# Idle products of ones on TensorE in the first part of a conditioned mixer and attention kernel

## The chip, the cores and the metric

One Trainium2 chip, all 8 cores. Each core runs the same program on its own 16 of the 128 sequences, with the whole set of weights, and nothing passes between cores. The metric is the device time in microseconds of the slowest core, as a median of runs.

## The reference

Two layers follow each other on x, of 128 sequences by 64 tokens by 256 features, with a condition of 256 features for each sequence.

The first layer makes its own weights from the condition:

```
h = gelu(layernorm(cond) @ W1 + b1)
w = h @ W2 + b2                      # 256 -> 8192
a1, b1_, a2, b2_ = split(w, 4)       # each 256 x rank 8, one set per sequence
y = gelu((x @ a1) @ b1_.T)
x = x + (y @ a2) @ b2_.T
```

The second is a transformer block with FiLM, in which scale and shift come from the condition:

```
h = film(rmsnorm(x), cond, film1)
Q, K, V = h @ q_w + q_b, h @ k_w + k_b, h @ v_w + v_b
x = x + softmax(Q K.T / 16) V @ proj_w + proj_b       # within each sequence
h = film(rmsnorm(x), cond, film2)
x = x + gelu(h @ mlp_w1 + mlp_b1) @ mlp_w2 + mlp_b2
```

All of it is float32.

## The kernel before

Each engine has a program written out by hand, in an order of its own, and waits on semaphores. Features lie on the partitions; a core's 1024 tokens are four chunks of 256 columns.

**The stream.** SyncE issues all loads on one queue, in the order of use: the pieces of the conditioner's large matrix W2 (8.4 MB) with the condition, the small vectors (the head, which also holds W1) and x among them, then the first FiLM weights, the query and key weights (qk_sb), the value and output weights, then the MLP's weights and the second FiLM's. W2 is cut into four quarters (a1, b1_, a2, b2_), and the first three into four pieces of 512 KB each.

**The conditioner on TensorE.** The condition is normalized by VectorE and ScalarE and turned by two small transposes (line 919). The first layer is eight products (line 941). Then the biases of the first two quarters are set (line 930), the constant of the scores is computed (line 1219), and each quarter is made by `factor` (line 989): per piece, a wait for its transfer and four products of 32 columns of hidden values with 256 columns of weights, which the profile counts as eight instructions. After a quarter, ScalarE copies it out; `a_transpose` (line 1016) or `order_b` (line 1036) turns it; `to_rank` (line 1029) multiplies x, or the gelu, into the rank, and `from_rank` (line 1044) comes back from it. The last quarter is done by halves (lines 1003, 1053, 1064), and the FiLM rows of the second layer (line 1077) are made between them.

**What follows.** `score_weights` (line 950) fuses the query and key weights into one matrix and needs qk_sb; the norm of the first chunk, keys, values, scores and the MLP follow it on TensorE in a fixed order to the end.

**Idle products.** `keep_busy(n)` already stands in the kernel before, at three places of the last quarter (line 1211). It multiplies a 128 x 128 matrix of ones with itself into a part of PSUM that nobody reads; the profile counts two instructions for each product. The part overlaps the column of the score constant, so a wait for `const_done`, which VectorE raises when it has read that column, stands ahead of the first use. The ones are set by GpSimd early in the program (line 425).

The order at the end of TensorE's program, in the part concerned:

```
factor_open(0); factor_open(1); ...        # hidden layer is ahead of these
(score constant, then the four pieces of quarter 0)
a_transpose(0)
to_rank(0)
factor_open(2)
(four pieces of quarter 1)
order_b()
factor(2, 0, 0); from_rank(); factor(2, 0, 1); factor(2, 1, 0)
factor_open(3); factor(2, 1, 1); a_transpose(1)
```

Of the kernel before, what the change touches and what calls it, by code (L numbers as in the profile page):

```python
# [27 lines left out]
P = 128  # L28
# [25 lines left out]
def build_program(nc):  # L54
# [21 lines left out]
    with ctx:  # L76
        def sb(name, shape, dt=F32):
            return ctx.enter_context(nc.sbuf_tensor(name, shape, dt))

        def sem(name):  # L80
            return ctx.enter_context(nc.semaphore(name))
# [4 lines left out]
        def w2c_sb(m):  # L86
            return stream[:, m, :].rearrange("p (k o g d) -> p k o g d", k=KT, o=2, g=R // 2)
# [3 lines left out]
        def last_rows(h, k, odd=None):  # L91
            at = (h * KT + k) * R * P
            if odd is None:
                return stream[:, 3, at:at + R * P]
            return stream[:, 3, at + odd * R * P // 2:at + (odd + 1) * R * P // 2]
# [44 lines left out]
        ones_f = sb("ones_f", [P, P])  # L140
# [63 lines left out]
        ps_q = [ctx.enter_context(nc.psum_tensor(f"ps_q{n}", [P, BANK], F32)) for n in range(UR)]  # L204
# [40 lines left out]
        memset_done = sem("memset_done")  # L245
# [20 lines left out]
        const_done = sem("const_done")  # L266
# [64 lines left out]
        def rows_of(c):  # L331

            return slice(c * P // NCH, (c + 1) * P // NCH)
# [36 lines left out]
        @block.sync  # L370
        def _(sp):
            for m in range(3):
                for k in range(KT):
                    for odd in range(2):
                        sp.dma_start(w2c_sb(m)[:, k, odd].rearrange("p g d -> p (g d)"),  # L375
                                     w2c_d[m, k, odd]).then_inc(w2c_in[m][k][odd], 16)
                        if (m, k, odd) == (0, 0, 0):
                            sp.dma_start(cond_sb[:, :], cond_d).then_inc(cond_in, 16)
                            sp.dma_start(head_sb[:, :], rows_d).then_inc(head_in, 16)
                            sp.dma_start(b2_sb[:, :, :], b2_d).then_inc(b2_in, 16)  # L380
                if m == 0:
                    sp.dma_start(x_t[:, :, :, :], x_d).then_inc(x_in, 16)
            for n in range(3):
                sp.dma_start(last_rows(n // KT, n % KT), w2c_pairs_d[n]).then_inc(pairs_in[n], 16)
            for odd in range(2):
                sp.dma_start(last_rows(KT - 1, KT - 1, odd), w2c_ends_d[odd]).then_inc(ends_in[odd], 16)
            sp.dma_start(film_raw[0][:, :, :], film_d[0]).then_inc(film_in[0], 16)
            sp.dma_start(qk_sb[:, :, :, :], qk_d).then_inc(qk_in, 16)
            sp.dma_start(vp_in_sb[:, :, :, :], vp_d).then_inc(vp_in, 16)
            sp.wait_ge(factor_mm, 1)  # L390
            sp.dma_start(w1_raw, w1_d).then_inc(w1_in, 16)
            sp.dma_start(film_raw[1][:, :, :], film_d[1]).then_inc(film_in[1], 16)
            sp.dma_start(w2_raw, w2_d).then_inc(w2_in, 16)
            for p in range(NP):
                for d in range(KT):
                    if (p, d) == (NP - 1, KT - 1):
                        for h in range(PC):
                            sp.wait_ge(out_done, KT * p + d + h + 1)
                            sp.dma_start(out_d[p, d][:, h * C:(h + 1) * C],
                                         out_sb[p][d][:, h * C:(h + 1) * C]).then_inc(out_stored, 16)  # L400
                    else:
                        sp.wait_ge(out_done, KT * p + d + 1)
                        sp.dma_start(out_d[p, d], out_sb[p][d]).then_inc(out_stored, 16)
            sp.wait_ge(out_stored, 16 * (NP * KT + PC - 1))
# [501 lines left out]

        @block.tensor
        def _(pe):
            def three(outp, w_hi, w_lo, r_hi, r_lo, start=True, stop=True):

                pe.matmul(outp, w_hi, r_hi, start=start, stop=False)  # L911
                pe.matmul(outp, w_lo, r_hi, start=False, stop=False)  # L912
                return pe.matmul(outp, w_hi, r_lo, start=False, stop=stop)  # L913

            pe.wait_ge(ident_made, 1)
            pe.wait_ge(cond_step, 3)
            for k in range(KT):
                last = pe.transpose(cond_ps[:, k * B:(k + 1) * B], cond_n[:, k * P:(k + 1) * P], ident[0:B, 0:B])  # L919
            last.then_inc(cond_turned, 1)  # L920

            def factor_open(m):

                if m < 2:
                    pe.wait_ge(sel_made, 1)
                    pe.wait_ge(b2_in, 16)
                else:
                    pe.wait_ge(factor_out, m - 1)
                if m < 3:
                    pe.matmul(factor_ps[m], sel[:, :], b2_sb[:, m, :], start=True, stop=False)  # L930
                else:
                    for h in range(KT):
                        pe.matmul(last_ps[h], sel[:, :], b2_sb[:, m, h * P:(h + 1) * P],
                                  start=True, stop=False)
# [4 lines left out]
            for j in range(KT):  # L939
                for k in range(KT):  # L940
                    last = pe.matmul(hidden_ps[:, j * B:(j + 1) * B], w1c_sb[:, k, j * P:(j + 1) * P], ln_t[:, k, :],
                                     start=(k == 0), stop=(k == KT - 1))
# [40 lines left out]
            def factor(m, k, odd):  # L983

                pe.wait_ge(w2c_in[m][k][odd], 16)
                ends = k == KT - 1 and odd == 1
                for g in range(R // 2):
                    last = pe.matmul(factor_ps[m][32 * g:32 * g + 32, :], hid[:, k, odd, :], w2c_sb(m)[:, k, odd, g, :],  # L989
                                     start=False, stop=ends)  # L990
                if ends:
                    last.then_inc(factor_mm, 1)
# [15 lines left out]
            def a_transpose(n):  # L1008

                pe.wait_ge(factor_out, 2 * n + 1)  # L1010
                if n == 0:
                    pe.wait_ge(order_made, 1)
                else:
                    pe.wait_ge(gz_done, 1)
                for k in range(KT):
                    last = pe.transpose(turned_ps[n][:, k * P:(k + 1) * P], a_rows[n][:, k * P:(k + 1) * P], chunk_order[:, :])  # L1016
                last.then_inc(a_turned, 1)

            def to_rank(n):

                pe.wait_ge(a_done, n + 1)
                if n == 0:
                    pe.wait_ge(x_in, 16)
                else:
                    pe.wait_ge(gz_done, NCH)
                for k in range(KT):
                    for c in range(NCH):
                        source = x_t[:, c, k, :] if n == 0 else gz[c][:, k, :]
                        last = pe.matmul(y_ps[rows_of(c), :], a_sb[n][:, k, rows_of(c)], source,
                                         start=(k == 0), stop=(k == KT - 1))  # L1030
                last.then_inc(y_mm, 1)

            def order_b():

                pe.wait_ge(factor_out, 2)
                pe.matmul(ordered_ps, chunk_order[:, :], b_rows[:, :], start=True, stop=True).then_inc(b_ordered, 1)

            def from_rank():

                pe.wait_ge(b_done, 1)  # L1040
                pe.wait_ge(y_done, 1)
                for d in range(KT):
                    for c in range(NCH):
                        last = pe.matmul(half(ps_c[c], d), b_sb[0][rows_of(c), d * P:(d + 1) * P], y_sb[0][rows_of(c), :],  # L1044
                                         start=True, stop=True)
                last.then_inc(z_mm[0], 1)
# [158 lines left out]
                                     gelu_lo[:, n % UR, rows], start=(n == tiles[0]), stop=(n == tiles[1]))  # L1205
                    last.then_inc(tail_mm, 1)

            def keep_busy(n):

                for _ in range(n):  # L1210
                    pe.matmul(ps_q[0][:, 0:P], ones_f[:, :], ones_f[:, :], start=True, stop=True)

            factor_open(0)
            factor_open(1)
            pe.wait_ge(hid_done, 2 * KT)
# [5 lines left out]
            for k in range(KT):  # L1221
                for odd in range(2):
                    factor(0, k, odd)
            a_transpose(0)
            to_rank(0)
            factor_open(2)
            for k in range(KT):
                for odd in range(2):
                    factor(1, k, odd)
            order_b()  # L1230
            factor(2, 0, 0)
            from_rank()
            factor(2, 0, 1)
            factor(2, 1, 0)
            factor_open(3)
            factor(2, 1, 1)
            a_transpose(1)
            pe.wait_ge(const_done, 1)
            keep_busy(2)
            last_factor(0, 0)  # L1240
            to_rank(1)
# [130 lines left out]
```

## Time and profile before

| | us |
|---|---|
| median of 3 runs | 122.36 (122.05 to 123.81) |
| the profiled execution | 122.77 |
| its longest span (core 6 and core 7) | 121.0 |
| its shortest span (core 4) | 119.0 |
| TensorE busy in that span | 104.0 (86%) |
| VectorE, ScalarE, GpSimd busy | 65.9, 56.4, 12.9 |

The span of a core runs from its first to its last instruction. The profile's times count from the start of the span of the core that they belong to.
### The profile page before, as it was taken

What the parts mean: (1) busy time and instruction counts of PE and PEld (TensorE: products, weight loads), DVE (VectorE), ACT (ScalarE), POOL (GpSimd) and SP (SyncE); (2) the same over time, 40 slices, a digit from 0 to 9 for tenths busy, and PEclk for the clock granted to TensorE, in tenths of its full rate; (3) what the DMA queues carried; (4) which work ended last, traced back from release to release, by engine and by line L of the source; (5) the groups of instructions that cost most, each with busy time, mean ns of one, the idle gap of its engine ahead of it and who ended that gap; (6) DMA issues with size and microseconds to landing.
All of it is one profiled execution on the core that took longest, in us unless ns stands there. A gap on an engine that the chain in (4) does not pass through costs nothing.

```text
span 121.0 us, 2055 instructions; the slowest of 8 cores (119.0 to 121.0 us)
## 1 busy us (share of the span) xinstructions
PE 104.0 (86%) x774; PEld 78.4 (65%) x774; DVE 65.9 (55%) x149; ACT 56.4 (47%) x122; POOL 12.9 (11%) x28
## 2 busy tenths in 40 slices
PE   0049968499889997999999799999999999999890
PEld 0047523144566755999987788788888888888580
DVE  0162011000114789999899999785398468302861
ACT  4052010014622498878887549787993055002400
POOL 7000000000003292000044000240000000000000
PEclk9999999955899999999999999999999999999999
DMA  2999999999999992000000000000000130000004
GB/s 60 291 264 303 316 356 299 340 320 356 322 326 324 324 336 104 5 3 0 5 0 0 0 0 0 5 0 0 0 0 0 50 129 3 0 0 0 0 0 173
DMA packets 4377, 15.17 MB, mean 125 GB/s; under 512 B 504, under 2 KB 776, under 8 KB 3984
## 3 DMA queue, kind: packets, MB, share of 16 engines
q1 hardware_dynamic: 4368, 15.04, 38.8%
q8 instruction: 6, 0.10, 0.3%
q14 instruction: 3, 0.02, 0.1%
HBM read 13.99 MB, written 1.05 MB: 124 GB/s over the span
## 4 chain that ended last, share of the span: by engine, by line
PE 66%; DMA 14%; DVE 9%; SPq 4%; ACT 2%; issue 2%; DVEq 0%
DMA stream<-cond_w 14%; PE ps_q L911 7%; PE ps_q L912 7%; PE ps_q L913 7%; PE ps_c L911 6%; PE ps_c L912 6%; PE ps_c L913 6%; PE ps_c L1106 4%; DVE stream L723 4%; PE ps_q L989 3%; SPq L375 3%; PE ps_c L1153 2%; DVE stream L720 2%; PE ps_q L1003 2%; PE ps_c L1044 2%
## 5 line engine op out<-in xcount | busy, mean ns | idle before, releaser
L554 ACT ACTIVATE x_sb<-ps_q,head_sb 128x512 f32<-128x512 f32 x16 | 11.0, 689 | 16.5 <-PE ps_q L913 16.5
L794 DVE TENSOR_TENSOR gelu_lo<-x_sb,gelu_hi 128x512 fp32r<-128x512 f32 x16 | 11.8, 739 | 3.7 <-ACT x_sb L554 2.9
L911 PE MATMUL ps_c<-gelu_hi,w_hi 128*128 128x512 f32 (+1 forms) x34 | 12.9, 380 | 0.7 <-DVE gelu_lo L794 0.7
L437 POOL TENSOR_TENSOR stream<-stream,film_sb 128x512 f32<-128x512 f32 x8 | 9.6, 1214 | 32.7 <-DVE stream L784 30.4
L911 PE MATMUL ps_q<-h_hi,w_hi 128*128 128x512 f32 x32 | 13.0, 405 | 0.0
L912 PE MATMUL ps_c<-gelu_hi,w_lo 128*128 128x512 f32 (+1 forms) x34 | 12.8, 377 | 0.0
L913 PE MATMUL ps_c<-gelu_lo,w_hi 128*128 128x512 f32 (+1 forms) x34 | 12.8, 377 | 0.0
L912 PE MATMUL ps_q<-h_hi,w_lo 128*128 128x512 f32 x32 | 12.5, 390 | 0.0
L913 PE MATMUL ps_q<-h_lo,w_hi 128*128 128x512 f32 x32 | 12.5, 390 | 0.0
L989 PE MATMUL ps_q<-stream,hid 128*32 128x256 f32 x96 | 9.6, 531 | 2.0 <-DMA stream<-cond_w 2.0
L677 DVE COPY a_sb<-ps_c 128x256 f32<-128x256 f32 x2 | 0.8, 424 | 17.9 <-PE ps_c L1016 17.9
L791 DVE CAST gelu_hi<-x_sb 128x512 fp32r<-128x512 f32 x8 | 3.4, 428 | 9.1 <-ACT x_sb L554 7.6
L911 PEld LDWEIGHTS ps_c<-gelu_hi,w_hi 128*128 128x128 f32 x34 | 6.4, 188 | 2.3 <-DVE gelu_lo L794 1.1
L723 DVE TENSOR_TENSOR stream<-stream,film_sb 128x512 f32<-128x512 f32 x8 | 7.7, 964 | 0.3
L989 PEld LDWEIGHTS ps_q<-stream,hid 128*32 128x32 f32 x96 | 3.1, 138 | 6.8 <-issue 3.5
L720 DVE TENSOR_TENSOR stream<-stream,rstd 128x512 f32<-128x512 f32 x8 | 6.0, 752 | 2.2 <-ACT rstd L512 2.2
L913 PEld LDWEIGHTS ps_c<-gelu_lo,w_hi 128*128 128x128 f32 x34 | 6.4, 188 | 1.2
L912 PEld LDWEIGHTS ps_c<-gelu_hi,w_lo 128*128 128x128 f32 x34 | 6.4, 188 | 1.2
L911 PEld LDWEIGHTS ps_q<-h_hi,w_hi 128*128 128x128 f32 x32 | 6.0, 188 | 1.3
L913 PEld LDWEIGHTS ps_q<-h_lo,w_hi 128*128 128x128 f32 x32 | 6.0, 188 | 1.3
L912 PEld LDWEIGHTS ps_q<-h_hi,w_lo 128*128 128x128 f32 x32 | 6.0, 188 | 1.1
L919 PE MATMUL ps_q<-ident,cond_n 16*128 16x16 f32 x2 | 0.4, 258 | 6.9 <-DVE cond_n L639 6.9
(156 smaller groups left out, 208.2 us busy)
## 6 DMA issues: line engine op xcount, KB each, us to landing
stream<-cond_w SPq DMA_DIRECT2D x15, 512.0 KB, 16.6
stream<-mlp_w SPq DMA_DIRECT2D x2, 1024.0 KB, 19.8
x_sb<-x_t SPq DMA_DIRECT2D x1, 1024.0 KB, 12.6
film_raw<-film SPq DMA_DIRECT2D x2, 512.0 KB, 19.1
out_t<-gz SPq DMA_DIRECT2D x3, 256.0 KB, 2.2
stream<-cond_w SPq DMA_DIRECT2D x2, 256.0 KB, 18.6
qk_sb<-qk_t SPq DMA_DIRECT2D x1, 512.0 KB, 18.7
vp_in_sb<-v_t_proj SPq DMA_DIRECT2D x1, 512.0 KB, 20.2
```

Source lines behind the costliest of these rows:

```text
L375: sp.dma_start(w2c_sb(m)[:, k, odd].rearrange("p g d -> p (g d)"), w2c_d[m, k, odd]).then_inc(w2c_in[m][k][odd], 16)
L437: pool.tensor_tensor(per_seq(to), per_seq(x1[c]), of_film(f, 0, c), ALU.mult).then_inc(gain_done[f], 1)
L554: act.activation(gelu_f[:, n % UR, :], u_slot[n % UR][:, :], ACT.Gelu, bias=cols["mlp_b1"][:, j:j + 1]).then_inc(gelu_done, 1)
L720: dve.tensor_tensor(h, h, rstd[n][c % 2][:, :].unsqueeze(1).broadcast_to([P, KT, C]), ALU.mult).then_inc(scaled[n], 1)
L723: dve.tensor_tensor(per_seq(h), per_seq(h), of_film(n, 1, c), ALU.add).then_inc(h_done[n], 1)
L791: dve.tensor_copy(gelu_hi[:, n % UR, :], gelu_f[:, n % UR, :]).then_inc(gelu_hi_done, 1)
L794: dve.tensor_tensor(gelu_lo[:, n % UR, :], gelu_f[:, n % UR, :], f32(gelu_hi[:, n % UR, :]), ALU.subtract).then_inc(gelu_lo_done, 1)
L911: pe.matmul(outp, w_hi, r_hi, start=start, stop=False)
L912: pe.matmul(outp, w_lo, r_hi, start=False, stop=False)
L913: return pe.matmul(outp, w_hi, r_lo, start=False, stop=stop)
L989: last = pe.matmul(factor_ps[m][32 * g:32 * g + 32, :], hid[:, k, odd, :], w2c_sb(m)[:, k, odd, g, :], start=False, stop=ends)
L1106: pe.matmul(half(ps_c[c], e), g[:, k, e * P:(e + 1) * P], hi[:, k, :], start=(k == 0 and g is g_hi), stop=False)
```

## The change

`keep_busy` is defined at the head of TensorE's program instead of near its end, and is called at more places: 7 products as soon as GpSimd's seventh clearing (the ones) is done, ahead of the wait for the normalized condition; 7 between the condition's transposes and the wait for the first layer's input; 8 behind the transposes of the first quarter, ahead of the products of x; one behind each of the second quarter's four pieces; and one in the third quarter, behind its second piece. The wait for `const_done` moves from the third quarter's end to ahead of the first quarter's transposes. These are 27 products more; nothing is taken out.

```diff
+            def keep_busy(n):
+                for _ in range(n):
+                    pe.matmul(ps_q[0][:, 0:P], ones_f[:, :], ones_f[:, :], start=True, stop=True)
...
+            pe.wait_ge(memset_done, 7)
+            keep_busy(7)
             pe.wait_ge(ident_made, 1)
             pe.wait_ge(cond_step, 3)
             for k in range(KT):
                 last = pe.transpose(cond_ps[:, k * B:(k + 1) * B], ...)
             last.then_inc(cond_turned, 1)
+            keep_busy(7)
...
             for k in range(KT):
                 for odd in range(2):
                     factor(0, k, odd)
+            pe.wait_ge(const_done, 1)
             a_transpose(0)
+            keep_busy(8)
             to_rank(0)
             factor_open(2)
             for k in range(KT):
                 for odd in range(2):
                     factor(1, k, odd)
+                    keep_busy(1)
             order_b()
             factor(2, 0, 0)
             from_rank()
             factor(2, 0, 1)
+            keep_busy(1)
             factor(2, 1, 0)
             factor_open(3)
             factor(2, 1, 1)
             a_transpose(1)
-            pe.wait_ge(const_done, 1)
             keep_busy(2)
```

## Rows read from the trace of the kernel before

**Rows 1.** The list of cores: span, then mean granted clock.
```profile
core 1: 120.5 us, clock 1.000
...
core 4: 119.0 us, clock 1.000
...
core 6: 121.0 us, clock 0.972
core 7: 121.0 us, clock 0.986
```

**Rows 2.** By stretch, core 6: busy of PE to POOL, PEclk, DMA share, GB/s.
```profile
23.00:24.00 1.00, 0.64 (x8) 0.16 (x8) 0.00 (x0) 0.00 (x0) 0.00 (x0) 1.00 1.06 397
24.00:30.00 6.00, 5.56 (x42) 2.52 (x42) 0.00 (x0) 2.00 (x5) 0.00 (x0) 0.50 1.02 337
31.00:60.00 29.00, 27.48 (x315) 21.19 (x314) 20.65 (x52) 18.83 (x47) 5.73 (x8) 1.00 0.53 174
60.00:121.00 61.00, 56.60 (x318) 46.92 (x316) 40.83 (x75) 30.51 (x61) 4.93 (x4) 1.00 0.05 18
```

**Rows 3.** Order of time, TensorE, core 6: start, duration, line, tile, idle before, releaser.
```profile
12.71 3.64 PE L989 MATMUL ps_q<-stream,hid 128*32 128x256 f32 x32
...
17.96 1.07 PE L1029 MATMUL ps_c<-x_sb,a_sb 128*32 128x256 f32 x16 [0.52 <-DVE a_sb L677]
...
19.59 1.07 PE L989 MATMUL ps_q<-stream,hid 128*32 128x256 f32 x16
22.04 0.64 PE L989 MATMUL ps_q<-stream,hid 128*32 128x256 f32 x8 [1.38 <-DMA stream<-cond_w]
...
40.30 1.89 PE L950 MATMUL ps_q<-qk_sb 128*128 128x256 f32 x8
```

**Rows 4.** Order of time, TensorE, core 1.
```profile
8.11 1.89 PE L941 MATMUL ps_q<-ln_t,head_sb 128*128 128x16 f32 x8 [0.66 <-DVE ln_t L644]
...
18.22 1.94 PE L1029 MATMUL ps_c<-x_sb,a_sb 128*32 128x256 f32 x16 [0.52 <-DVE a_sb L677]
...
21.23 3.64 PE L989 MATMUL ps_q<-stream,hid 128*32 128x256 f32 x32
...
38.52 0.65 PE L1077 MATMUL ps_q<-film_raw,head_sb 128*32 128x128 f32 x16 [0.99 <-DMA film_raw<-film]
...
39.91 1.92 PE L950 MATMUL ps_q<-qk_sb 128*128 128x256 f32 x8
```

**Rows 5.** Order of time, TensorE, core 7.
```profile
6.06 0.36 PE L919 MATMUL ps_q<-ident,cond_n 16*128 16x16 f32 x2 [6.06 <-DVE cond_n L639]
8.53 1.89 PE L941 MATMUL ps_q<-ln_t,head_sb 128*128 128x16 f32 x8 [2.11 <-DVE ln_t L644]
...
29.59 0.64 PE L989 MATMUL ps_q<-stream,hid 128*32 128x256 f32 x8 [0.40 <-DMA stream<-cond_w]
...
40.16 1.89 PE L950 MATMUL ps_q<-qk_sb 128*128 128x256 f32 x8
```

**Rows 6.** Order of time, TensorE, core 4.
```profile
29.44 0.64 PE L989 MATMUL ps_q<-stream,hid 128*32 128x256 f32 x8 [0.34 <-DMA stream<-cond_w]
...
38.44 1.96 PE L950 MATMUL ps_q<-qk_sb 128*128 128x256 f32 x8
```

**Rows 7.** Tile qk_sb on core 6: its DMA's issue, and from issue to landing.
```profile
L388 SPq DMA_DIRECT2D qk_sb<-qk_t x1: 635/635/635, 20.5 to 20.5; - x1
...
DMA to landing us min/median/max: 18.7/18.7/18.7
```

**Rows 8.** Chain of work that ended last, core 6: start, us, what.
```profile
32.88 0.45 PE ps_q L1211 x4
```

**Rows 9.** Order of time, TensorE, core 3.
```profile
30.45 1.01 PE L1211 MATMUL ps_q<-ones_f 128*128 128x128 f32 x4
31.39 1.08 PE L1003 MATMUL ps_q<-stream,hid 128*32 128x128 f32 x16
```

**Rows 10.** Order of time, GpSimd, core 6.
```profile
2.72 0.19 POOL L425 MEMSET ones_f<- 128x128 f32 x1
```

More of the change, by code:

```diff
@@ L1206, in last_downs @@
                     last.then_inc(tail_mm, 1)
-            def keep_busy(n):
-                for _ in range(n):
-                    pe.matmul(ps_q[0][:, 0:P], ones_f[:, :], ones_f[:, :], start=True, stop=True)
             factor_open(0)
```

## The prediction, made before the changed kernel was run

> **What bounds the kernel now.** I read the list of cores first, then the granted clock in stretches, then TensorE's instructions in order of time on several cores, and last the landing of single transfers. All eight cores run the same program on different batches, and the time is that of the slowest. The slowest, 6 and 7, took 121.0 us, core 1 took 120.5 at a full mean clock, core 4 took 119.0 [rows 1]. The profiled execution took 122.77 us, 1.77 more than its longest span.
>
> The reader should see two different lags there. The first is a clock that falls. On core 6 the granted clock is 1.00 from 23 to 24 us, then 0.50 from 24 to 30, which is the lower of its two levels (1.2 and 2.4 GHz), and 1.00 again from 31 to 60 [rows 2]. Before it fell, TensorE had waited 1.38 us for a piece of the conditioner's weights [rows 3]. Core 7 has a shorter one (mean clock 0.986 [rows 1]). A second thing stands only in the durations: the 32 products of the first quarter take 3.64 us although the clock column says 1.00, and 16 products of the same line take 1.07 us at 19.59 [rows 3]. So every core starts at the lower level, unmarked. Core 6 has left it by 17.96, where 16 products of x take 1.07 us; on core 1 the same 16 take 1.94 us and the whole second quarter still takes 3.64 [rows 3, 4].
>
> The second lag is the stream of weights. The DMA engines' share is about 1.0 through these stretches [rows 2], and TensorE's next stage can't begin before its operands land. Core 1, with no fall at all, waits 0.99 us for the first FiLM weights and starts the score weights (line 950) at 39.91 [rows 4]. Everything behind is then a fixed distance: end of span less start of line 950 is 80.6 us on core 1, 80.7 on core 6, 80.8 on core 7, 80.6 on core 4 [rows 1, 3 to 6]. So an edit ahead of line 950 is worth what it moves that start on the worst core, and no more. Core 6 starts it at 40.30, while its operand, issued at 20.5, landed 18.7 us later, at 39.2 [rows 3, 7]: there 1.1 us are TensorE's own lateness. Core 7 took its last piece of the third quarter from the stream at 29.59 and reached line 950 10.6 us later; core 4 took it at 29.44 and needed 9.0 us [rows 5, 6]. So core 7 lost 1.6 us behind the stream.
>
> **The change part by part.** It adds 27 products of ones and moves one wait. It removes nothing and no transfer is issued differently. One product is two instructions. At full clock four instructions hold the chain for 0.45 us, so one product is 0.22 us [rows 8]. At the lower level, on core 3, four instructions start at 30.45 and the next line at 31.39, so one is 0.47 us [rows 9].
>
> *Seven ahead of the transposes.* They wait for the seventh clearing by GpSimd, that of the ones, which ends at 2.9 us [rows 10]. At the lower level they take 7 x 0.47 = 3.3 us and end near 6.2; the transposes start at 6.06 on core 7, among the earliest, and wait there for the normalized condition. Cost 0 to 0.2 us; on core 7 the first layer then waits another 2.11 us for its own input, so I take 0 [rows 5].
>
> *Seven ahead of the first layer.* They take 1.55 us at full clock or 3.3 at the lower. The wait that they fill is 0.66 us on core 1 [rows 4] and 2.11 on core 7 [rows 5]. The layer starts later by 0.9 us (full) or 2.6 (lower) on core 1. Nothing else is queued but the rest of the conditioner.
>
> *The moved wait for the score constant.* VectorE writes it right after the product that it reads, which is issued ahead of the first quarter's products; the wait now stands behind them and behind ScalarE's copy of their result. It ends before it is asked: nothing. Without that cover it would stand ahead of the transposes of the first quarter at the price of one small VectorE instruction.
>
> *Eight behind those transposes.* 1.76 us (full) or 3.8 (lower), against the 0.52 us that TensorE idles there for the copy of the turned factor [rows 3]: 1.2 or 3.2 us later to x's products.
>
> *One behind each of four pieces, one in the third quarter.* Four times 0.22 is 0.9 us; the fourth lies in the time for which order_b waits for ScalarE's copy, and the others in waits for the stream where TensorE is ahead of it. The fifth, 0.22, lies in such a wait on core 7 (0.40 at 29.59 [rows 5]).
>
> *What comes back.* With the clock up, the first quarter's 32 products take 2 x 1.07 = 2.1 us in place of 3.64, on every core. Sum at x's products on a core like 6: 0.9 + 1.2 - 1.5 = 0.6 us late, and its next wait for the stream is 1.38 [rows 3]: covered. On a core like 1, x's products then win 0.9 and the second quarter 1.5: 1.8 us early at its end, all of which goes into longer waits for the stream. On SP nothing is moved: the transfers behind the first quarter's end are issued when the queue lets them.
>
> Whether 14 dense products from 3 us on bring the clock up is not in the trace of before, where no product of ones runs earlier than 30 us. Bounds: it rises before the first layer, or only where it did (by 18 on core 6, by the end of the second quarter on core 1). I take the first. On core 7 TensorE did nothing for its first 6.06 us [rows 5]; on cores 1 and 6 the clock was up only after stretches in which it worked with short gaps [rows 3, 4], and the change makes such a stretch begin at 3.
>
> If the falls go as well, the next thing that is late is the landing. Core 6 starts line 950 at 39.2 and ends at 39.2 + 80.6 = 119.8. Core 7 starts at 29.59 + 9.0 = 38.6 and ends at 119.4, or somewhat later if its own operand lands later. Core 1 gains nothing: its FiLM weights land when they land, so 120.5 stays. **The slowest core goes from 121.0 to 120.5, and the execution from 122.77 to 122.3.**
>
> One rule of the Trainium skill speaks against more work on TensorE in all cores at once. In the last half TensorE is busy 56.6 of 61 us at a granted clock of 1.00 [rows 2]. "TensorE: Matmul & The Clock Gate", Part 1, says that a current limit takes a die to 13/16 of the clock once three of its cores run dense matmuls, though not with operands of ones. The trace disagrees with it for this kernel's load: no such level stands in those rows.
>
> **The rivals.**
>
> *The fall stays.* Core 7 lost its 1.6 us behind its waits of the third quarter, where the change puts a single product (0.22 us). For: core 3's slow products at 30.45 [rows 9] are of the same place. Against: core 4 waited there too (0.34 at 29.44 [rows 6]) and didn't fall, and the second quarter is now filled. If one late core falls there, line 950 stays at 40.16 and the time at 122.8, no change.
>
> *Slower: products at the lower level.* If the first fourteen don't lift the clock, TensorE's chain becomes the bound ahead of the stream. On core 1: 2.6 ahead of the layer and 3.2 behind the transposes put x's products at 18.22 + 5.8 = 24.0. If the clock rises there, where it rose before, x's products win 0.9, the second quarter 1.5, and three uncovered products cost 0.7: 4.1 us late, less the 0.99 of wait for FiLM: line 950 is 3.1 us later and the time is 120.5 + 3.1 + 1.77 = 125.4. It decides from 1.0 us of lateness on core 1 at the end of the second quarter. For: on core 1 TensorE worked from 8.11 on and was still slow at 24 [rows 4]. Against: that work was of narrow shapes, and core 6 was fast by 18 [rows 3].
>
> *Faster: the stream lands earlier on the worst core.* Core 4 ends at 119.0 with the same program. If core 1's late landing is of this execution alone and all cores come near core 4, the time is 119.0 + 1.77 = 120.8. For: the spans at a full clock differ by 1.5 us [rows 1]. Against: the eight differ so within one execution, and the slowest of eight is likely to have a late one in every run.
>
> *A current limit.* If the added work made a limit bind over the 56.6 busy us of the last half, the lower level of the rows, 0.50, would add up to as much again; a twentieth of that is already over 2%. The dense second half shows no trace of one [rows 2]. The rule named above is of this kind; by its figure the last half would take 56.6 x 3/13 = 13 us longer, an estimate.
>
> **How the numbers follow.** Forecast 0.59, the fall stays 0.21, slower 0.10, the stream earlier 0.09, a limit 0.01. The profiled execution lies 0.41 us above the median of 122.36, so the median's slowest core stood near 120.6, where less is to be had; between 122.27 and 122.36 less the whole 0.5 I take 122.1. The forecast's own spread and the case of the fall reach from 121.2 (slowest core at 119.4, core 7's new end) to 123.3 (a fall on a core whose stream is late as core 1's: 122.8 and 0.5). That leaves out the slower case and half of the earlier stream. A measurement here tells about 2% from no change, which is 2.4 us: under 119.9 no core could get by these landings (0.02); over 124.8 only the slower case and the limit (0.08); the rest 0.90.
>
> **What would show it.** In the changed profile: sixteen products of x in about 1.07 us and a second quarter paced by waits for the stream on all cores (the early rise); a granted clock of 1.00 from 20 to 31 us on cores that fell (the falls); the start of line 950 at the landing of its operand, and span less that start near 80.6 (the floor). Wrong if x's products start after 20 us or take 1.9 us, if 0.50 still stands near 24 or 30 us, or if line 950's distance to the end has changed.

## The result and the profile after

The changed kernel took 122.94 us (median of 5 runs, 122.78 to 123.81), the kernel before 122.05 beside it (121.95 to 123.81). The ratio is 1.0094, with a 95% interval of 1.0054 to 1.0134: **slower by about 0.9 us** by the medians, where 0.3 us of gain had been forecast. The time itself lies inside the predicted range, the direction was wrong. The profiled execution took 122.78 us. The ratios here and below leave out executions in a slower state, which the kernel before shows as well, so they differ a little from the ratio of the medians.

The list of cores of the changed kernel comes first: span, then mean granted clock.

```profile
core 2: 121.0 us, clock 1.000
...
core 4: 120.9 us, clock 1.000
core 5: 118.2 us, clock 1.000
core 6: 120.8 us, clock 1.000
```

Core 5, at 118.2, ends earlier than any core in the profile of before. But cores 2, 4 and 6 end at 120.8 to 121.0 with a mean clock of 1.000, so no recorded fall explains them. The next view is TensorE in order of time on core 4, with the columns of [rows 3]. Line 912 is now the product of ones (1211 before), 926 the condition's transposes, 950 the first layer, 998 the pieces, 1038 x's products and 959 the score weights (950 before).

```profile
2.97 3.35 PE L912 MATMUL ps_q<-ones_f 128*128 128x128 f32 x14 [2.97 <-POOL film_mul L427]
6.78 0.36 PE L926 MATMUL ps_q<-ident,cond_n 16*128 16x16 f32 x2 [0.45 <-DVE cond_n L639]
7.07 3.35 PE L912 MATMUL ps_q<-ones_f 128*128 128x128 f32 x14
10.22 1.73 PE L950 MATMUL ps_q<-ln_t,head_sb 128*128 128x16 f32 x8
...
14.82 3.64 PE L998 MATMUL ps_q<-stream,hid 128*32 128x256 f32 x32
19.01 0.41 PE L1025 MATMUL ps_c<-chunk_order,a_rows 128*128 128x128 f32 x2 [0.55 <-issue]
19.25 1.95 PE L912 MATMUL ps_q<-ones_f 128*128 128x128 f32 x16
21.13 1.07 PE L1038 MATMUL ps_c<-x_sb,a_sb 128*32 128x256 f32 x16
...
22.76 0.64 PE L998 MATMUL ps_q<-stream,hid 128*32 128x256 f32 x8
23.33 0.49 PE L912 MATMUL ps_q<-ones_f 128*128 128x128 f32 x2
23.74 0.64 PE L998 MATMUL ps_q<-stream,hid 128*32 128x256 f32 x8
...
40.33 1.89 PE L959 MATMUL ps_q<-qk_sb 128*128 128x256 f32 x8
```

The reader should see the second seven: they take 3.35 us, at the lower level, and the first layer starts at 10.22, where it started at 8.11 on core 1 of before [rows 4]. The whole first quarter still takes 3.64. Only by 19.01 is the clock up. From 19.25 on TensorE waits for no transfer any more, only twice, 0.5 and 0.4 us, for a copy by ScalarE: the eight take 1.88 us, pieces with a product behind each stand 0.98 us apart, and line 959 starts at 40.33. Its operand, by the next view (tile qk_sb on core 4, issue and time to landing, as in [rows 7]), had landed at 20.3 + 17.9 = 38.2:

```profile
L388 SPq DMA_DIRECT2D qk_sb<-qk_t x1: 1047/1047/1047, 20.3 to 20.3; - x1
...
DMA to landing us min/median/max: 17.9/17.9/17.9
```

So core 4 is 2.1 us late by TensorE's own chain. On core 5, where the first seven run into the transposes without a pause, the same program goes as forecast:

```profile
6.26 0.39 PE L926 MATMUL ps_q<-ident,cond_n 16*128 16x16 f32 x2
6.58 1.95 PE L912 MATMUL ps_q<-ones_f 128*128 128x128 f32 x14
8.36 0.96 PE L950 MATMUL ps_q<-ln_t,head_sb 128*128 128x16 f32 x8
...
16.18 1.07 PE L1038 MATMUL ps_c<-x_sb,a_sb 128*32 128x256 f32 x16 [0.30 <-DMA x_sb<-x_t]
...
37.78 1.99 PE L959 MATMUL ps_q<-qk_sb 128*128 128x256 f32 x8
```

The second seven take 1.78 us there, the layer starts at 8.36, x's products wait for x at 16.18, and line 959 starts at its landing. From x's products to line 959 it is 19.20 us on cores 2, 4 and 6 (40.33 - 21.13 on core 4). Distance to the end is as before: 120.9 - 40.33 = 80.6 on core 4, 118.2 - 37.78 = 80.4 on core 5. Each of the five timed executions had at least one core at 121.0 us or later with a mean clock of 0.999 or more.

The fall of the third quarter is also still there, on core 7, where the products and the pieces behind 30.34 run at the lower level:

```profile
30.34 0.98 PE L912 MATMUL ps_q<-ones_f 128*128 128x128 f32 x4
31.26 1.08 PE L1012 MATMUL ps_q<-stream,hid 128*32 128x128 f32 x16
...
39.55 1.89 PE L959 MATMUL ps_q<-qk_sb 128*128 128x256 f32 x8
```

Core 1 has a fall that stands on no core in the profile of before: its first layer took 0.96 us from 9.14 on, at the higher level, but from 12 to 15 us the granted clock is 0.50, and the first quarter took 3.43 us.

### The profile page after: what moved, and what is told of

Same layout as the page of the kernel before. It is cut to its first block, busy times and chain, and to the rows that moved or that the text cites. A ratio compares the mean times of both kernels' runs of the same rounds, so it can differ in the third digit from the quotient of the medians.

```text
span 121.0 us, 2163 instructions; the slowest of 8 cores (118.2 to 121.0 us)
## 1 busy us (share of the span) xinstructions
PE 111.1 (92%) x828; PEld 86.5 (71%) x828; DVE 66.0 (55%) x149; ACT 56.3 (47%) x122; POOL 12.9 (11%) x28
## 4 chain that ended last, share of the span: by engine, by line
PE 79%; DVE 10%; DMA 3%; ACT 3%; issue 2%; SPq 0%; DVEq 0%; ACTq 0%
PE ps_q L916 7%; PE ps_q L918 7%; PE ps_q L917 7%; PE ps_q L998 7%; PE ps_q L912 6%; PE ps_c L916 6%; PE ps_c L918 6%; PE ps_c L917 6%; PE ps_c L1115 4%; DVE stream L723 4%; DMA cond_sb<-cond_head 3%; PE ps_c L1162 2%; PE ps_q L939 2%; DVE stream L720 2%; PE ps_q L1012 2%
## 5 line engine op out<-in xcount | busy, mean ns | idle before, releaser
L912 PE MATMUL ps_q<-ones_f 128*128 128x128 f32 x62 | 12.6, 356 | 3.0 <-POOL film_mul L427 3.0
L912 PEld LDWEIGHTS ps_q<-ones_f 128*128 128x128 f32 x62 | 10.6, 254 | 5.3 <-POOL film_mul L427 3.0
L998 PE MATMUL ps_q<-stream,hid 128*32 128x256 f32 x96 | 8.8, 472 | 0.0
## 6 DMA issues: line engine op xcount, KB each, us to landing
qk_sb<-qk_t SPq DMA_DIRECT2D x1, 512.0 KB, 19.2
vp_in_sb<-v_t_proj SPq DMA_DIRECT2D x1, 512.0 KB, 19.4
```

## The experiments

Theory 1 was that the second seven, at the lower level, make the late cores late. Theory 2 was that the products cost at either level, through the eight and the single ones. Theory 3 was that the stream was late. Ratios are to the kernel before, timed on the same chip; the runs were on three chips, so the ratios are to be compared and not the times.

| run | what it is | us | ratio, 95% interval |
|---|---|---|---|
| e1_no_second | without the seven ahead of the layer | 121.88 | 0.9960 (0.9925 to 0.9995) |
| e2_no_eight | without the eight | 122.09 | 1.0036 (0.9989 to 1.0083) |
| e3_no_singles | without the five single ones | 122.49 | 1.0008 (0.9968 to 1.0049) |
| e4_nine_first | nine ahead of the transposes | 121.92 | 1.0007 (0.9965 to 1.0048) |
| e5_five_first | five ahead of the transposes | 123.18 | 1.0107 (1.0073 to 1.0141) |
| e6_nine_third | nine, and three more in the third quarter | 123.43 | 1.0155 (1.0057 to 1.0253) |
| e7_no_second_third | as e1, and three more in the third quarter | 122.66 | 1.0055 (1.0024 to 1.0087) |
| e8_early_start | as e6, thirteen products from 1 us on | 123.03 | 1.0079 (1.0035 to 1.0123) |
| e9_second_alone | only the seven ahead of the layer | 122.81 | 1.0075 (1.0036 to 1.0113) |
| e10_eight_singles | only the eight and the five single ones | 121.88 | 1.0009 (0.9973 to 1.0046) |
| e11_no_second_again | e1 once more, on another chip | 121.85 | 1.0012 (0.9980 to 1.0044) |
| e12_singles_doubled | two behind each piece | 124.02 | 1.0184 (1.0121 to 1.0247) |

The experiments leave out idle products or add some; what the reference computes stays whole in all of them.

**One part taken out.** e1_no_second:

```diff
             last.then_inc(cond_turned, 1)
-            keep_busy(7)
```

> The changed kernel without the seven products ahead of the first layer. Theory 1 (on cores 2, 4 and 6 the clock hadn't risen, so these seven took 3.35 us and pushed the whole chain; the layer starts at 10.2 to 10.3 us there): the layer starts near 7.9 us on every core, x's products on the latest core start by 20 us in place of 21.2, line 959 is at most 39.3 in place of 40.4, and the time is 121.7 to 122.0. Theory 2 (the eight and the single ones cost at either clock, and the seven merely fill a wait that comes later anyway): x's products on the latest core still start near 21 us, and the time stays 122.7 to 123.0. Theory 3 (the stream is what is late): nothing changes, 122.9.

121.88: the whole loss is gone, as theory 1 had it, and theory 3 falls. On all cores the layer starts at 7.4 to 8.2 us and x's products by 19.4. On core 3 of that run the clock was up for the layer (1.06 us) and down again for the first quarter (3.64), though TensorE waited for nothing in between. The second view, with the columns of [rows 2], has the granted clock there, 0.50 from 10 to 14 us. So on this core a clock that was up at 8 us didn't last through the small products of the conditioner:

```profile
7.98 1.06 PE L949 MATMUL ps_q<-ln_t,head_sb 128*128 128x16 f32 x8 [0.66 <-DVE ln_t L644]
...
11.27 3.64 PE L997 MATMUL ps_q<-stream,hid 128*32 128x256 f32 x32
```

```profile
10.00:14.00 4.00, 4.00 (x33) 2.28 (x36) 0.16 (x1) 0.00 (x0) 0.00 (x0) 0.50 1.02 315
```

e2_no_eight:

```diff
             a_transpose(0)
-            keep_busy(8)
```

> The changed kernel without the eight products behind the first quarter's transposes. On the late cores these take 1.95 us of which 0.5 lie in a wait, so x's products come 1.4 us earlier. Theory 1: the late cores are still late by the seven at the lower level, x's products start at 19.8 us and line 959 at 39.0; the time is 121.6 to 122.0. Theory 2: the same start or earlier. Where clock falls between 17 and 24 us come back as in the kernel before, the gain is eaten: 122.3 and more. Theory 3: 122.9.

122.09, not told from before. In the profiled execution no core ran its second seven at the lower level throughout, so it says nothing of late cores; x's products were ready early, and on seven cores they waited for x. On core 0:

```profile
16.06 1.07 PE L1038 MATMUL ps_c<-x_sb,a_sb 128*32 128x256 f32 x16 [2.08 <-DMA x_sb<-x_t]
...
18.73 1.08 PE L998 MATMUL ps_q<-stream,hid 128*32 128x256 f32 x8 [0.94 <-DMA stream<-cond_w]
...
20.47 1.08 PE L998 MATMUL ps_q<-stream,hid 128*32 128x256 f32 x8
```

The clock then fell between 16 and 25 us on these seven cores (a piece with its product now takes 1.74 us), and still their line 959 started at 37.9 to 39.6, 0.0 to 1.2 us behind the landing of its operand: slack that the stream gives swallowed most of it.

e3_no_singles:

```diff
                     factor(1, k, odd)
-                    keep_busy(1)
...
             factor(2, 0, 1)
-            keep_busy(1)
```

> The changed kernel without the five single products. On core 2 of the changed kernel a piece with its product takes 0.99 us (22.84 to 23.83 and so on) with no wait, where pieces alone take 0.54. Theory 2 (a single product between other work costs 0.42 to 0.45 us, not the 0.22 of the prediction, where TensorE is behind the stream): the way from x's products to line 959 shrinks from 19.2 us to 17.5, the late cores reach line 959 at their landing near 38.7, and the time is 121.3 to 121.9. Theory 1: x's products on late cores still start at 21.2 us, but less is behind them: the time falls by up to the same 1.6 us where no clock falls; with falls near 24 us it is 122.3 or more. Theory 3: 122.9.

The time went back to that of before (1.0008), less than theory 2 had hoped. Its core 5 was late like core 4 above, and yet started line 959 at its landing:

```profile
21.37 1.07 PE L1038 MATMUL ps_c<-x_sb,a_sb 128*32 128x256 f32 x16
...
23.00 1.93 PE L998 MATMUL ps_q<-stream,hid 128*32 128x256 f32 x32
...
37.28 0.64 PE L1086 MATMUL ps_q<-film_raw,head_sb 128*32 128x128 f32 x16 [0.25 <-DMA film_raw<-film]
...
38.68 1.99 PE L959 MATMUL ps_q<-qk_sb 128*128 128x256 f32 x8
```

Four pieces take 1.93 us here, so they follow each other by 0.43 us ((1.93 - 0.64) / 3), where with a product behind each they stood 0.98 to 0.99 apart. **A single product between two pieces costs 0.55 us, not 0.22.** From x's products to line 959 it is now 17.3 us, of which 0.25 is a wait for FiLM's weights. Between 21 and 35 us the granted clock fell on five cores.

e12_singles_doubled:

```diff
                     factor(1, k, odd)
-                    keep_busy(1)
+                    keep_busy(2)
```

> The changed kernel with two products in place of one behind each of the second quarter's four pieces. Theory 2b (on a core behind the stream one product between two pieces costs 0.56 us, of which a second one right behind the first adds its bare 0.21 to 0.42 us): the pieces of late cores are 1.2 to 1.4 us apart in place of 0.99, x's products still start at 21.2 us, line 959 on late cores is at 41.2 to 42.0 and the time is 123.7 to 124.5. Rival 3 (the singles lie in waits, as the prediction had it): 122.9, no change from the changed kernel.

124.02, as theory 2b had it. Core 3, the slowest:

```profile
22.58 0.64 PE L998 MATMUL ps_q<-stream,hid 128*32 128x256 f32 x8
23.15 0.71 PE L912 MATMUL ps_q<-ones_f 128*128 128x128 f32 x4
23.79 0.64 PE L998 MATMUL ps_q<-stream,hid 128*32 128x256 f32 x8
...
40.83 1.89 PE L959 MATMUL ps_q<-qk_sb 128*128 128x256 f32 x8
```

The pieces stand 1.21 us apart: a second product right behind the first adds 0.22 to 0.23. What makes the first one dearer by 0.33, no run shows. Line 959 starts at 40.83, a little ahead of the 41.2 that theory 2b gave for late cores.

**The seven ahead of the layer alone.** e9_second_alone takes out the first seven (their wait stays), the eight and the singles:

```diff
             pe.wait_ge(memset_done, 7)
-            keep_busy(7)
...
-            keep_busy(8)
...
-                    keep_busy(1)
...
-            keep_busy(1)
```

> Of the 27 products only the seven ahead of the first layer; the others are taken out. Theory 1 (the seven at the lower level are what makes cores late, but the lateness is seen only as far as the whole sum exceeds the slack ahead of line 959): the seven take 3.35 us on most cores, the layer starts at 9.7 to 10.7 us and x's products at 19.5 to 20.5, and from there to line 959 are 17.2 us, not 19.2, so line 959 is at its landing (37.5 to 38.5). The time is that of the kernel before, 121.8 to 122.3. Rival 1 (these seven alone make the whole loss): 122.7 to 123.2.

Theory 1 missed here: 122.81, so of the 27 products these seven alone are enough for most of the loss. Core 4, the slowest:

```profile
7.12 3.35 PE L912 MATMUL ps_q<-ones_f 128*128 128x128 f32 x14
10.27 1.73 PE L949 MATMUL ps_q<-ln_t,head_sb 128*128 128x16 f32 x8
...
20.24 1.94 PE L1037 MATMUL ps_c<-x_sb,a_sb 128*32 128x256 f32 x16 [0.52 <-DVE a_sb L677]
...
23.25 3.64 PE L997 MATMUL ps_q<-stream,hid 128*32 128x256 f32 x32
...
40.31 1.89 PE L958 MATMUL ps_q<-qk_sb 128*128 128x256 f32 x8
```

They take 3.15 us, the layer is at 10.27 as in the changed kernel, and here x's products and the whole second quarter (3.64 from 23.25) are still at the lower level. Line 959 comes at 40.31, the same lateness by another way; its operand had landed at 38.3. The delay by the seven isn't enough by itself: they ran at the lower level on all eight cores (3.24 us or more by their rows), and seven of the eight still started line 959 at 37.5 to 38.7. On core 1 the layer came later still, and the same wait stood ahead of x's products, but these ran at the higher level, and line 959 started 0.2 us behind its landing at 38.5:

```profile
10.53 1.73 PE L949 MATMUL ps_q<-ln_t,head_sb 128*128 128x16 f32 x8
...
20.47 1.07 PE L1037 MATMUL ps_c<-x_sb,a_sb 128*32 128x256 f32 x16 [0.52 <-DVE a_sb L677]
...
38.73 1.89 PE L958 MATMUL ps_q<-qk_sb 128*128 128x256 f32 x8
```

Why the level was up by then on one core and not on the other, no run shows.

e10_eight_singles takes out both groups of seven:

```diff
-            pe.wait_ge(memset_done, 7)
-            keep_busy(7)
...
-            keep_busy(7)
```

> The changed kernel without both groups of seven: the eight and the five single products stay. Theory 1: the layer starts at 7.4 to 8.9 us, the eight run at the lower level (3.8 us) on cores whose clock isn't up by 16.9, x's products start at 19 to 21 us there, and the time is 122.2 to 122.8. Rival 2 (the seven ahead of the transposes did nothing, as the clock that they raised fell again by 11 us on the four cores of the run without the second seven): as the run without the second seven, 121.7 to 122.0.

121.88 and 1.0009. Rival 2 was right on the time: the first seven are no part of any gain. The mean granted clock was 0.995 or more on all cores in all twelve executions, so the eight and the singles do stop the falls. But the time is that of the kernel before. x's products start at 18.8 to 19.8 us, and by then the chain is just at its landings; on the slowest core, 4, it waits for this one:

```profile
37.99 0.65 PE L1083 MATMUL ps_q<-film_raw,head_sb 128*32 128x128 f32 x16 [0.27 <-DMA film_raw<-film]
```

FiLM's weights are 0.27 us late there, and the span was 120.2. What the falls had cost came back as products on TensorE and as the landings behind.

**More or fewer ahead of the transposes.** e5_five_first and e4_nine_first:

```diff
             pe.wait_ge(memset_done, 7)
-            keep_busy(7)
+            keep_busy(5)        # e4: keep_busy(9)
```

> The changed kernel with five products in place of seven ahead of the condition's transposes. They end near 5.4 us, so TensorE idles 0.8 to 1.7 us on every core before the condition comes. Theory 1a (that gap decides whether the clock is up for the second seven): most cores run the second seven in 3.35 us, their layer starts at 10.0 to 10.5 us and x's products at 21 us, and the time is 122.9 to 123.3, at or above the changed kernel's. Theory 1b (chance decides, whatever the gap): the share of late cores is as with seven, about 3 in 8, and the time is 122.9 as well, but the profile shows early cores with the gap.

> The changed kernel with nine products in place of seven ahead of the condition's transposes. In the changed kernel the four cores whose first seven ended before the condition was normalized (TensorE idle for 0.39 to 0.54 us) ran the second seven at the lower level, the four without that gap had a risen clock by 7 to 8 us. Theory 1a (the gap decides): with nine there is no gap, the second seven take 1.8 to 2.7 us on every core, x's products start by 18 us everywhere, and the time is 121.3 to 121.9, set by landings and falls. Theory 1b (chance decides, not the gap): one or more cores in each run still run the second seven at 3.35 us, the chain on them is up to 0.5 us later still, and the time is 122.9 to 123.5. Theory 2: two more products cost up to 0.9 us more, 122.9 to 123.5.

123.18 and 121.92. With five, TensorE idled 0.67 to 1.59 us ahead of the transposes on every core and the second seven took 3.25 to 3.36 us on all eight. Core 3, the latest:

```profile
2.97 2.50 PE L912 MATMUL ps_q<-ones_f 128*128 128x128 f32 x10 [2.97 <-POOL film_mul L427]
7.05 0.36 PE L926 MATMUL ps_q<-ident,cond_n 16*128 16x16 f32 x2 [1.58 <-DVE cond_n L639]
7.34 3.35 PE L912 MATMUL ps_q<-ones_f 128*128 128x128 f32 x14
10.49 1.73 PE L950 MATMUL ps_q<-ln_t,head_sb 128*128 128x16 f32 x8
```

With nine there is no pause, and they took 1.83 to 2.65 us on all eight. Core 5:

```profile
7.11 0.39 PE L926 MATMUL ps_q<-ident,cond_n 16*128 16x16 f32 x2
7.43 1.92 PE L912 MATMUL ps_q<-ones_f 128*128 128x128 f32 x14
9.18 0.96 PE L950 MATMUL ps_q<-ln_t,head_sb 128*128 128x16 f32 x8
```

That speaks for theory 1a as to the clock (as to the time, nine gain nothing: 1.0007), but not for a rule: over the profiled executions of the four kernels that have seven and seven (the changed one, e2, e3 and e12: 32 cores), a pause of 0.2 us or more ahead of the transposes went with a first layer at 10.0 us or later on 10 of 17 cores, no pause with none of 15. In e2 all four cores with a pause were early. So the pause decides in part, and what decides the rest stays open.

**Towards a faster version.** e6_nine_third, e7_no_second_third and e8_early_start fill the waits of the third quarter, behind which core 7 fell:

```diff
             factor(2, 1, 0)
+            keep_busy(1)
             factor_open(3)
+            keep_busy(1)
             factor(2, 1, 1)
+            keep_busy(1)
             a_transpose(1)
```

e8 also reads a tile of its own that GpSimd sets first, with `keep_busy(13)` in the place of nine.

> Nine products ahead of the transposes, and three more single ones in the third quarter (ahead of and behind the opening of the last quarter, and behind the last piece), all in waits that cores ahead of the stream have. Theory 4 (with nine, what is left ahead of the landings is the fall near 30 us, which cost one core of the run with nine about 1.3 us): the clock doesn't fall on any core, the slowest core is at its landing plus 80.7, 119.0 to 119.6, and the time is 120.8 to 121.5. Rival (the falls stay, or the three products delay late cores by 0.5 us each): 122 to 122.6.

> The changed kernel without the seven ahead of the first layer, with the same three single products in the third quarter. In the run without the seven, four cores fell behind the waits of the third quarter and were the slowest (120.1 to 120.6). Theory 4: no fall, slowest core near 119.5, time 121.0 to 121.6, below the run without the seven (121.9). Rival: x's products start at 18.1 to 19.4 us there, so that the chain is close behind the stream, and three more products at 0.56 us put it behind: line 959 near 40 on late cores, 121.9 to 122.6.

> The same as the run with nine and three single ones in the third quarter, but the products read a tile of ones of their own that GpSimd sets first of all, and thirteen of them start near 1.1 us in place of nine at 3.0. At the lower level 13 x 0.47 = 6.1 us, so they end near 7.2 at the latest. Theory 1a: the clock rises by 5 to 6 us on every core, all cores run the second seven in 1.83 us, the layer starts by 8.9 us, x's products at the landing of x (15.5 to 16.5). The time is as in the run with nine and third-quarter products or up to 0.3 us below: 120.7 to 121.4. Rival (an earlier clock is no use, as the stream paces TensorE from 16 us on, and thirteen products hold up the condition on early cores): the same time within 0.3 us, or 0.3 above.

Theory 4 fell: 123.43, 122.66 and 123.03. No core of the three profiles fell near 30 us any more, but in e7 the way from x's products to line 959 grew to 20.3 us (19.47 to 39.78 on core 4), 1.1 more. Two of the three added products cost 0.42 us each there and the third lies in a wait; the rest goes with a granted clock of 0.95 in that stretch. In e6 and e8 falls came earlier instead: in e6 near 12 us on two cores and from 23 us on two, in e8 near 11 us on five and from 21 us on core 0. The next view is this core of e8; its layer was at 8.76:

```profile
18.91 0.64 PE L1001 MATMUL ps_q<-stream,hid 128*32 128x256 f32 x8 [0.84 <-DMA stream<-cond_w]
...
20.16 0.64 PE L1001 MATMUL ps_q<-stream,hid 128*32 128x256 f32 x8 [0.19 <-DMA stream<-cond_w]
...
21.41 1.08 PE L1001 MATMUL ps_q<-stream,hid 128*32 128x256 f32 x8
```

It waits for the stream at 18.91 and again at 20.16, and from 21.41 on a piece takes 1.08 us; line 959 came at 40.40 there, 1.7 us behind its landing. An early TensorE thus waits for the stream, and its clock can fall there. It need not: core 4 of e8 had its layer earliest, at 7.95, waited for the stream 0.67, 0.36 and 0.79 us in the same quarter, and kept its clock. e6 is not explained as well: on cores 1 and 6 of its profile, the slowest, line 959 came 1.9 and 1.4 us behind its landing after the falls from 23 us on, but end of span less start of line 959 was 82.2 us as well, with 3.9 us from the last VectorE instruction to the end where it was 2.1 to 2.6 on the other cores. That is the final store, and why it took longer was not found out.

e11_no_second_again repeated e1:

> The changed kernel without the seven ahead of the first layer once more, with more rounds: if the earlier ratio of 0.996 is no accident of its chip and hour, 0.993 to 0.999, about 121.7; if it is, 1.000 to 1.004.

1.0012. The 0.996 of e1 didn't hold, and no version was found that beats the kernel before.

## Why the prediction was wrong

**The failed step is the choice between the bounds of the clock.** Of "it rises before the first layer, or only where it did", the prediction took the first. On cores 2, 4 and 6 the fourteen products didn't lift it; it was up at 19 us, and the 2.6 us that stood in the text as the price "at the lower level" fell due (0.66 us of wait against 3.15 of products: 2.5). One late core sets the time and there were eight chances for one, which the weight of 0.59 against 0.10 ignored. e1, e5 and e9 show this step: without the seven the loss goes; with five first, where all eight cores ran the seven at the lower level, it stays (1.0107); and the seven without the other products make a loss of 0.75%.

**The slower rival had the mechanism and not the size.** It put x's products at 24.0 us on the late cores and the time at 125.4; they came at 21.1 to 21.2, mostly because the eight ran at full clock, 1.88 us and not 3.8, and the time was 122.9.

**The single products were mis-sized.** 0.22 us is the price of a second one in a row (e12 measures 0.22 to 0.23); alone between pieces one is 0.55 (e3). On late cores no wait covers it: from the first piece's start to the last one's, 22.76 to 25.72 on core 4, three products add 1.7 us where that rival had 0.7. The loss needs this term too: core 4 was 2.1 us behind its landing, the way from x's products to line 959 is 1.9 us shorter without the singles (19.2 and 17.3), and without them the time was again that of before (e3). So neither the seven nor the singles overrun the slack of a late core whose clock is up at x's products; their sum does.

**What comes back came on half the cores.** The first quarter was to take 2.1 us "on every core". It took 1.9 to 2.3 us on cores 0, 3, 5 and 7, 3.64 on the three late cores and 3.43 on core 1, where the clock had risen and fell again.

**The floor was placed too late, its rule was right.** Line 959 keeps its distance to the end in all the profiles but for a few cores (80.3 to 81.0 us on nearly all), and cores ahead of the chain start it at their landings. But the landing of core 1 of before was late in that execution: in the changed one landings lie at 37.6 to 39.0 us, and the kernel before reached 120.67 us in one run. That was the condition of the rival of the earlier stream; it held in this execution, and what it could give was lost to the late cores.

**Falls.** The fall near 24 us still came on core 3 of the changed kernel, that near 30 on core 7 (1.9 us behind its landing, 39.55 against 37.6), as that rival had it. That its time, 122.8, lies near the measured one, and that the range, whose upper end comes from it, holds 122.94, is luck: the slowest cores of the profile are not those that fell. The eight alone with the singles (e10) did end the falls, without a gain.

**The rest.** The moved wait and the first seven cost nothing that a run shows. The current limit of the Trainium skill ("TensorE: Matmul & The Clock Gate", Part 1) takes a die to 13/16 of the clock once three of its cores run dense matmuls. No such level stands in the profile of the changed kernel, and e10, with more work on TensorE than the kernel before, has a full clock. One profile shows a level of another size: in that of e7 seven cores stood at 0.95 from 18 us or earlier to the end. Line 959's distance to the end was 80.6 to 81.0 us on them, nearly as elsewhere, so behind that line it cost a few tenths of a us at most.

## What to carry to other kernels

Idle work that is to raise a clock is paid at the low clock, and in an engine's program order it delays what stands behind it; put no more of it than fits into the wait at the low price, and count on the core for which it doesn't work, as one of eight sets the time. Price a filler in its place, between two other kinds of work, not in a row of its own kind, and set the sum of all fillers against the slack: two groups that each fit into it can overrun it together. Where a stream paces the engine, a fall costs only what exceeds the slack ahead of the next landing, and being earlier buys longer waits, in which the clock can fall.

## What the runs showed of the hardware that was not expected

- A clock that had risen fell again while TensorE's row shows no wait: on core 3 of e1 the first layer took 1.06 us from 7.98 on, near the price of the higher level, and during the biases behind it the granted clock fell to 0.50. The first rise has no mark in the column: 14 instructions of line 912 take 3.35 us on core 4 of the changed kernel and 1.95 on core 5, with 1.00 on both.
- In the changed kernel the four cores that waited 0.4 to 0.5 us ahead of the transposes all had their layer at 10.2 to 10.3 us; in e2 four cores waited 0.5 to 0.8 us there and had it at 8.7 to 8.8. The transposes tell the two apart: the second seven start 0.29 to 0.30 us behind their start on the former and 0.19 to 0.24 on the latter, so the level had changed by then; what decided it, no run shows.
- The first layer's eight small products take 1.73 us (core 4 above) to 1.89 (core 1 of before [rows 4]) at the lower level and 0.96 at the higher one (core 5 above); the prediction had counted no gain there.
